# Second attention by pairs of heads, with projected q and k in place of joined weights

**Profiler page.** The page is one execution under the profiler, slowest core; times in us unless marked ns, Lnnn a source line. Parts: engine busy times, 40 slices in busy tenths (PEclk is TensorE's granted clock), DMA queues, the critical chain, the costliest instruction groups (busy, mean ns, idle before and its releaser), DMA issues. The chain is left out here.

```text
span 431.1 us, 10388 instructions; the slowest of 8 cores (423.7 to 431.1 us)
## 1 busy us (share of the span) xinstructions
PE 336.5 (78%) x3833; PEld 270.9 (63%) x3833; DVE 297.6 (69%) x786; ACT 284.7 (66%) x416; POOL 223.6 (52%) x187
## 2 busy tenths in 40 slices
PE   2776988889888799887779972277999999679583
PEld 1544666667666577666579861255776677468583
DVE  1477898888888879887735757835777777526532
ACT  2469899998989789997841325254777778516332
POOL 3008787897879878998940212004366667610000
PEclk9989899999999989998969995568899999858898
DMA  5324599998999999999999200263588978930000
GB/s 154 86 61 112 127 185 219 217 216 191 198 214 145 193 218 201 225 212 218 171 232 199 74 0 0 55 215 73 116 146 149 148 137 169 171 75 0 2 0 12
DMA packets 214385, 59.62 MB, mean 138 GB/s; under 512 B 203712, under 2 KB 212800, under 8 KB 214336
## 3 DMA queue, kind: packets, MB, share of 16 engines
q1 hardware_dynamic: 214336, 58.96, 73.7%
HBM read 8.48 MB, written 0.13 MB: 20 GB/s over the span
## 5 line engine op out<-in xcount | busy, mean ns | idle before, releaser
L612 POOL TENSOR_TENSOR hl_job<-p_job,hl_job 128x128 f16<-128x128 f32 (+7 forms) x128 | 160.3, 1288 | 35.8 <-DVE hl_job L1259 21.5
L997 ACT ACTIVATE p_job<-p_job,neg_max 128x128 f32<-128x128 f32 (+7 forms) x128 | 92.1, 763 | 0.8 <-DVE neg_max L1124 0.8
L625 POOL TENSOR_TENSOR hl_two<-probs,hl_two 128x1024 f16<-128x1024 f32 (+1 forms) x32 | 52.6, 1653 | 63.7 <-ACT probs L1007 30.8
L1124 DVE CUSTOM_DVE_ANT_0 p_job<-big,mask 128x1024 f32<-128x1024 f32 (+3 forms) x64 | 64.7, 1019 | 11.9 <-PE big L809 11.3
L816 PE MATMUL av<-v_all,pT_job 128*128 128x65 f16 x576 | 61.6, 196 | 11.5 <-DMA pT_job<-hl_job 11.4
L995 ACT ACTIVATE hl_job<-p_job,neg_max 128x1024 f16<-128x1024 f32 (+3 forms) x64 | 62.9, 983 | 10.4 <-DVE neg_max L1124 6.3
L816 PEld LDWEIGHTS av<-v_all,pT_job 128*128 128x128 f16 x576 | 53.8, 98 | 24.6 <-issue 22.6
L817 PE MATMUL av<-v_all,pT_job 128*128 128x64 f16 x576 | 61.3, 197 | 0.0
L818 PE MATMUL av<-v_all,pT_job 128*128 128x65 f16 x576 | 61.1, 195 | 0.0
L818 PEld LDWEIGHTS av<-v_all,pT_job 128*128 128x128 f16 x576 | 54.4, 101 | 0.0
L817 PEld LDWEIGHTS av<-v_all,pT_job 128*128 128x128 f16 x576 | 54.3, 99 | 0.2
(11 more groups left out here) (321 smaller groups left out, 886.2 us busy)
## 6 DMA issues: line engine op xcount, KB each, us to landing
h_nat<-in_L_ffn_h_w SPq DMA_DIRECT2D x2, 1024.0 KB, 9.6
pT_job<-hl_job SPq DMA_TRANSPOSE x64, 5.3
w_qk<-in_L_attn_Wqkv_w SPq DMA_DIRECT2D x2, 512.0 KB, 8.5
w_nat<-in_L_ffn_w_w SPq DMA_DIRECT2D x3, 256.0 KB, 6.1
x_tok<-in_x SPq DMA_DIRECT2D x2, 256.0 KB, 4.4
w_qk<-in_L_attn_wq SPq DMA_DIRECT2D x8, 64.0 KB, 3.9
w_qk<-in_L_attn_wk SPq DMA_DIRECT2D x8, 64.0 KB, 4.4
w_vo<-in_L_attn_wv SPq DMA_DIRECT2D x1, 512.0 KB, 6.8
```

The lines of the kernel that those rows point to most:

```text
L612: nc.gpsimd.tensor_tensor(hl_of(n, e)[:, WIDTH + columns.start:WIDTH + columns.stop], p_of(n, e)[:, columns], hl_of(n, e)[:, columns], ALU ...
L625: nc.gpsimd.tensor_tensor(part_of(h, m, 1), probs[:, h % 2, SLOT_KEYS[m]], part_of(h, m, 0), ALU.subtract).then_inc(pl_done, 1)
L997: nc.scalar.activation(place, place, ACT.Exp, scale=-1.0, bias=bias).then_inc(exp_done, 1)
L1124: nc.vector.tensor_tensor_reduce(out=p_of(n, e)[:, columns], in0=(big, small)[size][e][:, 0:keys], in1=mask[:, S - keys:S], scale=-SCALE, ...
```

**Old kernel.**

| what | value |
|---|---|
| time, median of 3 runs | 431.65 us (429.83 to 434.67) |
| profiled execution: its time, span of its slowest core | 432.84 us, 431.1 us |
| busy over the span: PE, DVE, ACT, POOL | 78%, 69%, 66%, 52% |
| first attention, 80 to 140 us: PE, DVE, ACT, POOL busy | 51.55, 51.57, 55.97, 51.11 us of 60 |
| end of the first output, 226 to 250 us: PE, DVE, ACT busy | 22.94, 14.40, 5.81 us of 24 |
| 280 to 290 us: PE, DVE, ACT busy; granted clock | 8.13, 3.14, 4.58 us of 10; 0.59 |
| 290 to 300 us: PE, DVE, ACT busy; granted clock | 7.05, 5.36, 5.99 us of 10; 0.83 |
| 330 to 340 us: PE, DVE, ACT, POOL busy; granted clock | 9.58, 7.69, 6.93, 5.85 us of 10; 1.00 |
| first score product of the second attention | 282.28 us |
| last head: big exponentials begin | 373.30 us |
| negation of a small tile, 128x512, on VectorE | 682 ns |
| rest of a 128x256 item on VectorE (qkT_lo, first attention) | 0.42 us |
| normalisation: 4 sums and 128x256 outputs of two heads (first attention); sum with ghost | 0.18 + 0.42 us; 0.15 us |
| rest of a 128x512 joined-weight item on VectorE | 686 ns |
| score product big<-xT_hi,y_hi, 128 high, 512 wide: from one to the next at full clock | 0.23 us |

**Task.**

```python
QKV = inputs @ Wqkv_w.T + Wqkv_b
scores = jnp.einsum('bhqd,bhkd->bhqk', Q, K) / math.sqrt(HEAD_DIM)
scores = scores + mask[None, None]
m = jnp.max(scores, axis=-1, keepdims=True)
z = jnp.exp(scores - m)
S = z / (jnp.sum(z, axis=-1, keepdims=True) + ghost.reshape(1, -1, 1, 1))
A = jnp.einsum('bhqk,bhkd->bhqd', S, V)
...
x = _layernorm(x + _L0_attn_ref(x, ...), axis=-1)
x = _layernorm(x + _L0_ffn_ref(x, ...), axis=-1)
x = _layernorm(x + _L1_attn_ref(x, ...), axis=-1)
x = _layernorm(x + _L1_ffn_ref(x, ...), axis=-1)
```

**Patch.** The joined weights go. In their place each pair of heads gets an item `qkw2` (the transposed weights of q and k), two items `k2` (512 keys each) and one `q2` (256 queries), all with high and low part and with the biases added as they are emptied. The scores of a pair are 64-high products, the two heads in turn on the upper and lower rows. The second attention goes in eight rounds of two heads; a round also holds the items of the next pair, and the products with the values follow two rounds behind. probs, hl_two and pT_two get four slots each (before 2, 2 and 3), the sums and the normalisation are done for two heads at once, and both PSUM banks of the values are used in turn.

```diff
--- before.py
+++ after.py
@@ -160,32 +149,47 @@
     return steps + [("heads_end", 0)] + output(0, LAG)
-def joined_weights():
-
-    return [("item", "a", (j,), "AD", OUT_RING) for j in range(4)] + [("item", "yb", (0,), "D", OUT_RING)]
+def second_items(p, ring):
+
+    yield "item", "qkw2", (p,), "AD", ring
+    for half in range(2):
+        yield "item", "k2", (p, half), "AD", ring
+    yield "item", "q2", (p,), "AD", ring
 def second_heads():
-    y = lambda h: [("item", "y", (h,), "AD", SECOND_RING)] if h < H else []
-    score = lambda h, m: [("s2", h, m), ("neg2", h, m)]
-    values = lambda h, t: [("av2", h, t)] if h >= 0 else []
-    steps = [("item", "xT", (1, j), "AD", WIDE_RING) for j in range(2)] + [("item", "xsT", (0,), "AD", WIDE_RING)]
-    steps += [("item", "y", (0,), "AD", WIDE_RING), ("heads", 1)]
-    early, late = value_items(1, [0], SECOND_WIDE), value_items(1, [1], SECOND_RING)
-    for i in range(H + SECOND_LAG):
-        h = i - SECOND_LAG
-        fill = early[3 * i:3 * i + 3] if i < SECOND_LAG else late[h:h + 1]
-        if i < H:
-            steps += score(i, 0) + y(i + 1) + values(h, 0) + ([("cast2", i - 1)] if i else [])
-            steps += [("exp2", i, 0)] + values(h, 1) + score(i, 1) + fill + values(h, 2)
-            steps += [("exp2", i, 1)]
+    first = list(second_items(0, WIDE_RING))
+    steps = [("item", "xT", (1, j), "AD", WIDE_RING) for j in range(2)] + [first[1], ("item", "xsT", (0,), "AD", WIDE_RING)]
+    steps += first[2:] + [("heads", 1)]
+    early, late = value_items(1, [0], VALUE_RING), value_items(1, [1], VALUE_RING)
+    for n in range(PAIRS + SECOND_LAG):
+        m = n - SECOND_LAG
+        if n >= PAIRS:
+            if n == PAIRS:
+                steps.append(("hi2", n - 1))
+            steps += [("av2", m, 0), ("av2", m, 1), ("norm2h", m)]
+            continue
+        if n + 1 < PAIRS:
+            items = list(second_items(n + 1, HEAD_RING))
         else:
-            steps += ([("cast2", i - 1)] if i == H else []) + values(h, 0) + values(h, 1) + values(h, 2)
-        steps += [("norm2h", h)] if h >= 0 else []
-        if 8 <= h < 10:
-            steps.append(("item", "wo", (1, h - 8), "A", SECOND_RING))
+            items = [("item", "wo", (1, j), "A", HEAD_RING) for j in range(2)]
+        if n < SECOND_LAG:
+            turn = early[4 * n:4 * n + 4]
+        else:
+            turn = [s[:4] + (VALUE_RING[1 - m % 2:2 - m % 2],) for s in late[2 * m:2 * m + 2]]
+        half = len(turn) // 2
+        values = [[("av2", m, e)] if m >= 0 else [] for e in range(2)]
+        rests = [("rest",) + s[1:] for s in items]
+        steps += [("s2", n, BIG)] + items[0:2] + values[0]
+        steps += [("neg2", n, BIG, 0)] + rests[0:2] + [("neg2", n, BIG, 1), ("exp2", n, BIG, 0)] + items[2:4]
+        steps += [("hi2", n - 1)] if n else []
+        steps += rests[2:4] + [("now",) + s[1:] for s in turn[0:half]]
+        steps += [("s2", n, LITTLE), ("exp2", n, BIG, 1)] + values[1]
+        steps += [("neg2", n, LITTLE, e) for e in range(2)] + [("exp2", n, LITTLE, e) for e in range(2)]
+        steps += [("norm2h", m)] if m >= 0 else []
+        steps += [("now",) + s[1:] for s in turn[half:]]
     return steps + [("heads_end", 1)]
...
@@ -203,9 +207,9 @@
     steps += {0: [("bias_parts",)], 1: [("bounds", 1)], 2: [("scale", 1)]}.get(part, [])
     steps.append(("item", "proj", (0, second), "D", OUT_RING))
     if part == 2:
-        steps += [("item", "wv", (1, j), "AD", OUT_RING) for j in range(2)] + joined_weights()[:2]
+        steps += [("item", "wv", (1, j), "AD", OUT_RING) for j in range(2)]
     if part == 3:
-        steps += joined_weights()[2:]
+        steps.append(("item", "qkw2", (0,), "AD", OUT_RING))
     return steps
...
@@ -302,12 +305,9 @@
         pT_job = sb("pT_job", [P, 6, 18, P], F16, rows)
         rows.close()
         joined = ExitStack()
-        a_all = sb("a_all", [P, H, 2, P], F32R, joined)
-        hl_two = sb("hl_two", [P, 2, 6 * BANK], F16, joined)
-        y_hi = sb("y_hi", [P, 2, NQ], F32R, joined)
-        y_lo = sb("y_lo", [P, 2, NQ], F32R, joined)
-        probs = sb("probs", [P, 2, 3 * BANK], F32, joined)
-        pT_two = sb("pT_two", [P, 3, 24, P], F16, joined)
+        probs = sb("probs", [P, 4, 3 * BANK], F32, joined)
+        hl_two = sb("hl_two", [P, 4, 6 * BANK], F16, joined)
+        pT_two = sb("pT_two", [P, 4, 24, P], F16, joined)
         joined.close()
         h_a = [sb(f"h_a_{part}", [P, NC, NQ], F32R) for part in ("hi", "lo")]
         h_b = [sb(f"h_b_{part}", [P, NC, NQ], F32R) for part in ("hi", "lo")]
...
-                elif step[0] in ("exp2", "cast2"):
-
-                    if step[0] == "exp2" and step[2] == 1:
-                        continue
-                    h, m = step[1], 0 if step[0] == "exp2" else 1
-                    sp.wait_ge(pl_done, 2 * h + m + 1)
-                    if h >= 3:
-                        sp.wait_ge(av_done, FIRST_JOBS + 3 * (h - 3) + (2 if m == 0 else 3))
-                    sp.dma_start(pT_two[:, h % 3, TURNED[m], :], hl_two[:, h % 2, BOTH[m]],
-                                 transpose=True).then_inc(turned_two[m][h % 2], 16)
+                    for i in range(2):
+                        load(b_qk[:, i, :], bias[i * E:(i + 1) * E].rearrange("(c p) -> p c", p=P), column_w, scattered=True)
+                elif step[0] == "hi2":
+                    n = step[1]
+                    for size in (BIG, LITTLE):
+                        for e in range(2):
+
+                            sp.wait_ge(pl_done, count_of(n, size, e))
+                            if n >= 2:
+                                sp.wait_ge(av_done, FIRST_JOBS + 2 * (n - 2) + e + 1)
+                            sp.dma_start(pT_two[:, slot_of(n, e), TURNED[size], :], hl_two[:, slot_of(n, e), BOTH[size]],
+                                         transpose=True).then_inc(second_turned(n, size, e), 16)
...
-                elif kind == "a":
+                elif kind == "qkw2":
                     pe.wait_ge(qk2_in, 32)
-                    for k, h in enumerate(joined_heads(w[0])):
-                        r = half_of(h)[0]
-                        last = mm(ps[:, P * k:P * k + P], w_qk2[r, 0, h // 2, :], w_qk2[r, 1, h // 2, :], start=True, stop=True)
-                elif kind == "yb":
-                    pe.wait_ge(column_w, 16 * 6)
-                    for k in range(PAIRS):
-                        last = mm(ps[:, 2 * k:2 * k + 2], w_qk2[:, 1, k, :], bq_nat[:, k, :], start=True, stop=True)
-                elif kind == "y":
-                    h = w[0]
-                    after("a", item_of_head(h))
+                    last = transposes(ps, [w_qk2[:, i, w[0], :] for i in range(2)])
+                elif kind == "k2":
+                    p, half = w
+                    after("qkw2", p)
+                    after("xT", 1, half)
+                    r = slice(half * BANK, (half + 1) * BANK)
+                    last = three(ps[:, :], qkT_hi[:, p % 2, P:2 * P], qkT_lo[:, p % 2, P:2 * P], xT_hi[:, r], xT_lo[:, r])
+                elif kind == "q2":
+                    p = w[0]
+                    after("qkw2", p)
                     after("xsT", 0)
-                    last = three(ps[:, 0:NQ], a_all[:, h, 0, :], a_all[:, h, 1, :], xsT_hi[:, :], xsT_lo[:, :])
+                    last = three(ps[:, 0:NQ], qkT_hi[:, p % 2, 0:P], qkT_lo[:, p % 2, 0:P], xsT_hi[:, :], xsT_lo[:, :])
...
@@ -840,40 +849,50 @@
                                         pT_job[:, 3 * e + n % 3, 9 + k, :], v_all[:, h, j, :], j == 0, j == m)
                 last.then_inc(av_done, 1)
-            def second_scores(h, m):
-
-                n, slot, side = FIRST_NEGS + 2 * h + m, SLOT_OF[m], h % 2
-                place = (big, small)[m][side]
-                if m == 0:
-                    after("y", h)
-                free(*((2 * side, 2 * side + 1) if m == 0 else (4 + side,)))
-
-                pe.wait_ge(neg_done, n - 3)
-                q = slice(slot * P, (slot + 1) * P)
-                for at in range(0, (slot + 1) * BANK, BANK):
-                    r = slice(at, at + BANK)
-                    last = three(place[:, r], y_hi[:, side, q], y_lo[:, side, q], xT_hi[:, r], xT_lo[:, r])
-                last.then_inc(mx_done, 1)
-
-            def second_values(h, t):
-
-                m = t // 2
-                slot = SLOT_OF[m]
-                if h == 0 and t == 0:
-                    free(6)
-                if t == 0:
-
-                    pe.wait_ge(norm_done, FIRST_GROUPS + h)
-                if t != 1:
-
-                    pe.wait_ge(turned_two[m][h % 2], 16 * (h // 2 + 1))
-                at = slot * (D + 1)
-                for k in range(4):
-                    j = 4 * (t % 2) + k
-                    hi = TURNED[m].start + j
-                    last = weighted(av_ps[0][:, at:at + D + 1], pT_two[:, h % 3, hi, :],
```

(153 more changed lines are left out.)

57 lines of the change are left out of this document (25 added, 32 removed).

**Effect.** Slower: a run takes 7.7% more time than it did.

The changed kernel takes 466.3 us (median of 4 runs, 464.98 to 467.42) and the kernel before, run beside it, 433.16 us: a ratio of 1.077, 95% interval 1.069 to 1.086. It is slower by 33 us. Some executions of a kernel are some per cent slower than its others, so from here on times are medians of all executions, and ratios with their intervals are taken without the slow ones.

A forecast was written before the change was run, and what follows sets the result against it. It took the order of exponential, value tile, subtraction and negation on VectorE and ScalarE, 10.8 us for two heads, to bound the second attention; 431.65 - 3 + 2 - 3 = 427.7 us, predicted as 427.5, range 418 to 437 us.

The forecast's parts named there:

- rounds -3: Second attention, first score product to last head's exponentials: 89.5 us instead of about 92.5 us, 3 us less.
- k items ahead of the first scores +2: Before the second attention's first scores: two k items cost about 2 us at the low clock there.
- joined weights -3: Ahead of the first layernorm on VectorE: four 0.69 us rests of the joined weights go, giving about 3 us.
- the strongest way to end slower: Second attention: VectorE the limit at 80% through pair handoffs, rounds over 12 us, last pair late; about 438 us.
- A term put at nothing: the first attention: First attention: the prediction's sum gives it no change; it serves only as source of VectorE's 86% share.
- At the share of 86% ... that is 89.5 us.: Second attention's eight rounds: VectorE's about 77 us of work at the first attention's 86% share takes 89.5 us.
- Its figure of 92.5 us for the kernel before: Second attention before the change: first score product to last head's exponentials took about 92.5 us.
- 10.1 us of VectorE predicted for two heads: Second attention: VectorE's work for two heads after the change, including 1.4 us more for the new rests.
- 9.4 of ScalarE predicted: Second attention: ScalarE's work for two heads after the change, about 9.4 us.
- Whose order is the same: First attention: its order is the second's, so VectorE's 86% share there was applied to the new rounds.
- No term for the end of the second attention: After the last exponentials: no term in the sum; late last-pair subtractions and transposes only in the 438 us slower case.
- TensorE is not what the stretch waits for.: Second attention: score products for two heads fall from about 4.1 to 2.1 us, which is worth little.

**Why the prediction was wrong.**

The prediction was 427.5 us, with 418 to 437 as the range; the kernel took 466.3 us. It forecast a gain of 4 us from three terms (rounds -3, k items ahead of the first scores +2, joined weights -3) and gave 438 us for the strongest way to end slower.

**The main cause.** Two things make nearly all of the 33 us, 17.8 and 11.8 us, shown each by itself. (1) The change frees 64 bytes ahead of the big buffers, so the DMA transposes of the unchanged first attention read from addresses 64 bytes off a multiple of 512: their median duration went from 2370 to 2922 ns on one core, and the last was issued at 242.1 instead of 222.8 us (median of eight cores). With an unused tile of 64 bytes back, and nothing else, the changed kernel took 448.5 instead of 466.3 us, and the kernel before with such a tile added 448.6 us, 4.2% more than without. In two kernels with the order of (2) mended and the buffers put in another order, it took 449.5 us with the source of the transposes alone off, and 431.7 with the target alone off. (2) In seven of the eight rounds of the second attention the items of the next pair (its turned weights, k and q) stand in line with the exponentials: a steady round lasted 14.1 us against the 10.8 us for two heads before. With the item of the turned weights (qkw2) made two rounds ahead, on top of the 64 bytes, the kernel took 436.7 us instead of 448.5, which is 1.005 (1.000 to 1.010) of the one before. With the items of pairs 2 to 7 left out instead, the second attention took 28.8 us less, twice the 14.4 us of VectorE's work that went with them. How much of (2) is the waiting and how much the lower clock that came with it was not separated.

**A term put at nothing: the first attention.** The prediction has no term for it and gives no reason, and this is the step that failed with the largest number, 19.3 us. Its instructions are the same, but the tile declarations in the diff are part of the program: 17 of the 36 us by which core 7 is longer were there before the second attention began. The trace of before already said that this stretch hangs on the transposes: the DMA share from 60 to 220 us was 1.15 on core 7, and value products waited 10.9 us for them.

**"At the share of 86% ... that is 89.5 us."** This is the term of the sum that was mis-sized: VectorE's work of about 77 us over its share in the first attention, for the stretch from the first score product to the last head's exponentials. The stretch took 102.7 us, 13.1 more than before (89.6, medians of eight cores), where the prediction said 3 less. Its figure of 92.5 us for the kernel before was off as well: 282.28 to 373.30 us are 91.0 us on the core that it read, and from there its own sum gives 1.5 us less. The work was right to within a tenth: 10.1 us of VectorE predicted for two heads, 9.2 measured, 9.4 of ScalarE predicted, 8.8 measured. But VectorE was busy for 9.2 of 14.1 us, 65%, not 86%. "Whose order is the same" does not hold: the first attention spreads the five items of a pair over three of its four rounds, the second has all four in one round, in a row that depends on itself (qkw2, its rest, k2, k2, q2), on the two banks of the small scores. With the work unchanged and qkw2 ahead, a round at the full clock ran in 10.9 us with VectorE busy for 9.1 of them, 84%, near the share that the prediction had assumed, and one at a mean clock of 0.86 in 12.4 us, 74%; the stretch then took 86.9 us.

**No term for the end of the second attention.** From the last head's exponentials to the last value product took 15.4 us instead of 10.2, and still 14.1 us with qkw2 ahead: the low parts of two heads stand in a row on GpSimd, and the last transpose starts 9.0 us behind the exponentials instead of 4.4. Together with the rounds, the second attention took 16.5 us more. The prediction had this late end only among the ways to be slower.

**"TensorE is not what the stretch waits for."** Right of the pace of its products: the four products 64 high that start at 356.51 us take until 356.98, 0.24 us for two of them. But its clock had no term. In that round after, TensorE waits 1.90 us for q_lo, the rest of the next pair's q; from 353 to 356 us its clock is 0.50, and the products of the next value item, which stand ahead of the next big scores, start 0.43 us apart instead of 0.23.

**The start: two k items ahead of the first scores +2, joined weights gone -3.** From the last transpose to the first exponentials took 61.5 us in both kernels (median of eight cores), not 1 less. No run took the two apart.

**The strongest way to end slower** named handoffs by pair and rounds over 12 us. The handoffs and the late end were right for the second half, and 14.1 us is worse than it allowed. VectorE as the limit was not: it was busy for 65% of a round. The way could not give more than 438 us, since it priced only the second attention.

**What to carry to other kernels.**

Read the allocations of a diff like its instructions: where DMA transposes read from SBUF, look at the address of their source before and after, and pad the small tiles ahead of it. When work is regrouped, compare the order of one round with the order that the assumed share was read from; a chain of items (product, emptying, rest, next product) that stands in front of the exponentials in a shared plan costs its latency every round, and making its first link one round earlier can be free. Where heads go in pairs, look at what the last pair still has to do behind its exponentials. An equal amount of work says little of the time: here the same 9.2 us ran in 14.1, 12.4 and 10.9 us.

**What the runs showed of the hardware.**

**A transpose whose source in SBUF is 64 bytes off.** On core 7, from 60 to 220 us, the DMA engines moved 198 to 210 GB/s in the kernels with hl_job, which the transposes read, on a multiple of 512 (85504 or 67072), and 183 to 185 GB/s with it at 85440, 85568 or 94784; the median duration of a transpose in the queue went from about 2.4 to 2.9 us. Moving pT_job, which they write, did nothing (210 GB/s at 94784). Only multiples of 512 and places 64 bytes beside them were tried, so from which multiple on it is slow stays open. One row of a transposed block is 128 numbers of 16 bits, 256 bytes, and 204736 of the 215409 packets of the changed kernel are under 512 bytes. The Trainium skill, page "DMA: Bandwidth & Descriptors", section "How a descriptor splits into AXI transactions", states that a read has to begin at a 256-byte boundary, and that a descriptor which does not begins at the boundary below and fetches bytes it does not use. The traces agree: the three kernels with the source off (the change, the kernel before moved, and the one with the source alone off) have every row crossing such a boundary, and those on multiples of 512 have none. No run here shows the transactions themselves. The same page of the Trainium skill, section "DMA Transpose (X-bar)", asks for 32-byte alignment; 64 bytes off keeps that, and it cost 4% of this kernel all the same.

**The clock of TensorE in a round with a gap.** Granted clock on core 7 of the changed kernel, microsecond by microsecond in a round (window, its length, busy us of PE, PEld, DVE, ACT, POOL, granted clock, DMA share, GB/s):

```profile
349.00:350.00 1.00, 0.43 (x2) 0.00 (x0) 1.00 (x2) 1.00 (x4) 0.32 (x1) 1.00 0.00 0
350.00:351.00 1.00, 0.00 (x0) 0.00 (x0) 1.00 (x3) 1.00 (x2) 1.00 (x2) 1.00 0.00 0
...
353.00:354.00 1.00, 1.00 (x21) 1.00 (x18) 0.61 (x3) 0.96 (x2) 1.00 (x1) 0.50 2.66 37
354.00:355.00 1.00, 1.00 (x5) 0.81 (x4) 0.77 (x3) 0.37 (x1) 1.00 (x2) 0.50 0.54 114
355.00:356.00 1.00, 1.00 (x5) 0.35 (x3) 0.00 (x0) 0.01 (x1) 1.00 (x1) 0.50 1.27 274
```

TensorE is busy for 0.43 us of the two from 349 to 351, and goes at half its clock (1.2 of 2.4 GHz) from 353 to 356 us, while it is busy. A gap alone does not decide it. With the turned weights made two rounds ahead, a gap of 1.86 us ahead of the small scores was followed by 0.50 in one round, and one of 1.87 us in the next round was not:

```profile
346.04 0.50 PE L874 MATMUL small<-k_lo,q_hi 64*128 64x512 f32 x2 [1.87 <-DVE q_lo L1091]
```

```profile
348.00:349.00 1.00, 1.00 (x12) 0.71 (x8) 0.93 (x5) 1.00 (x2) 1.00 (x2) 1.00 0.02 2
```

The first of these rounds, at 0.86 on the mean, took 12.43 us and the second, at 1.00, 10.89, with equal work. That the lower clock makes all of these 1.5 us was not tried by itself.
